# Second loop of a graph network kernel: destination rows picked by one float32 product per tile instead of three bf16 ones

### What is the reference?

```python
src, dst = (edge_index[0], edge_index[1])
em = jnp.concatenate([x[src], x[dst]], axis=-1)
em = jax.nn.relu(layer_norm(em @ msg_w + msg_b, msg_g, msg_beta))
em = em * edge_weights[:, None]
msgs = jax.ops.segment_sum(em, dst, num_segments=num_nodes)
```

### What was edited?

In the second loop the window is no longer split. The one-hot matrix is written as float32, into two buffers of its own, one of them the room of the bf16 one; a tile takes one float32 product with the loaded window itself. The split's two ScalarE and two VectorE operations per chunk go. TensorE waits for the window's load where it waited for the split, and SyncE loads the destinations and the window of chunk k+2 only when the last product of chunk k is done, where it waited for chunk k's split.

```diff
+        hot = [oht_room, take(CH)]
...
                         if n == 0:
+                            sp.wait_ge(s.split, k + 1)
+                            settle(sp)
                             sp.wait_ge(s.mask, nth(k + 1, 0))
                         else:
+                            sp.wait_ge(s.m, nth(k, NB))
+                            settle(sp)
                             sp.wait_ge(s.rel, k + 1)
                         settle(sp)
                         c = load_pair(n, s, k + 2, v)
...
                 if b == 0:
                     pe.wait_ge(s.oh, k + 1)
-                    pe.wait_ge(s.split, k + 1)
+                    pe.wait_ge(s.win[v], turns(s, k, v, 2, 16, last))
...
-                    for p in range(3):
-                        i = nc.tensor.matmul(msg_bank[b][:, j * P:(j + 1) * P], oht[0:W, v, t * P:(t + 1) * P], dws[0:W, v, p, :],
-                                             start=False, stop=(t == t1 - 1 and p == 2), skip_group_check=True)
+                    i = nc.tensor.matmul(msg_bank[b][:, j * P:(j + 1) * P], hot[v][0:W, t * P:(t + 1) * P], dwin[0:W, v, :],
+                                         start=False, stop=(t == t1 - 1), skip_group_check=True)
...
-                    if b == 0 and there(k, -1, end):
-                        split_high(msg, k + 1, (u + 1) % U)
-                    if b == 2 and there(k, -1, end):
-                        split_mid(msg, k + 1, (u + 1) % U)
...
-                    dve.tensor_scalar(oht[0:W, v, :], dstb[0:W, v, :], node_id[0:W, v:v + 1], None, ALU.is_equal).then_inc(s.oh, 1)
+                    dve.tensor_scalar(hot[v][0:W, :], dstb[0:W, v, :], node_id[0:W, v:v + 1], None, ALU.is_equal).then_inc(s.oh, 1)
...
                         if b == 1:
-                            split_rest(msg, k + 1, (u + 1) % U)
                             one_hot(msg, k + 1, (u + 1) % U)
...
                         if b == 3:
-                            split_low(msg, k + 1, (u + 1) % U)
                             msg_prob(k + 1, (u + 1) % U, 1)
```

More of the change, by code:

```diff
@@ L175, in gnn_layers @@
         dstb = take(CH).bitcast(I16).rearrange("p (u e) -> p u e", u=2)
-        oht = take(CH).bitcast(BF16).rearrange("p (u e) -> p u e", u=2)
+        oht_room = take(CH)
+        oht = oht_room.bitcast(BF16).rearrange("p (u e) -> p u e", u=2)
         dws = take(3 * D).bitcast(BF16).rearrange("p (u s f) -> p u s f", u=2, s=3)
@@ L542, in slot @@
                         settle(sp)
-                        sp.wait_ge(s.split, k + 1)
-                        settle(sp)
                         if n == 0:
+                            sp.wait_ge(s.split, k + 1)
+                            settle(sp)
                             sp.wait_ge(s.mask, nth(k + 1, 0))
                         else:
+                            sp.wait_ge(s.m, nth(k, NB))
+                            settle(sp)
                             sp.wait_ge(s.rel, k + 1)
@@ L1270, in _ @@
                     raw_features(1, RAW_FEATURES.index(g))
-            split_high(msg, 0, 0)
-            split_mid(msg, 0, 0)
             all_pairs(act, msg_slot, last, 1)
@@ L1814, in _ @@
             msg_relative(0, 0)
-            split_rest(msg, 0, 0)
             one_hot(msg, 0, 0)
-            split_low(msg, 0, 0)
             msg_prob(0, 0, 0)
```

### What did one profiled run look like?

How to read it: one execution, slowest core, us unless ns; L and a number is a source line. 1 busy time by engine, 2 the same in 40 slices (tenths; PEclk the granted TensorE clock), 3 DMA queues, 4 the chain that set the end, 5 groups by cost and what they waited for, 6 DMA issues and landing times.

```text
span 3060.2 us, 45012 instructions
## 1 busy us (share of the span) xinstructions
PE 1868.9 (61%) x10001; PEld 1385.8 (45%) x10064; DVE 1536.2 (50%) x5042; ACT 1033.6 (34%) x3847; POOL 1614.3 (53%) x1709
## 2 busy tenths in 40 slices
PE   5466776666677666666645555565555655655655
PEld 4244554454455445454533444444444444444444
DVE  7344444444454444456654454455445445445456
ACT  5133333333333333334432333233333323323235
POOL 5555565656565666640445545545555555555530
PEclk8788889889888988998777777777767777777778
DMA  8322222222222223225422222222222222222213
GB/s 213 113 69 74 74 70 75 76 69 76 75 76 75 71 75 76 75 63 135 123 57 62 65 60 72 64 60 69 66 61 69 65 61 68 66 62 68 66 51 89
DMA packets 222657, 233.58 MB, mean 76 GB/s; under 512 B 116266, under 2 KB 166332, under 8 KB 222533
## 3 DMA queue, kind: packets, MB, share of 16 engines
q0 software_dynamic: 55168, 114.83, 15.0%
q1 hardware_dynamic: 165958, 117.37, 14.0%
q10 hardware_dynamic: 1472, 0.73, 0.1%
HBM read 196.29 MB, written 36.46 MB: 76 GB/s over the span
## 4 chain that ended last, share of the span: by engine, by line
PE 29%; issue 26%; another core or an unknown queue 24%; DVE 10%; ACT 8%; DMA 1%; ACTq 1%; SPq 0%; DVEq 0%
PE psum L961 7%; PE psum L943 7%; PE psum L948 5%; ACT room L1184 3%; ACT room L1175 3%; PE psum L870 2%; DVE room L1759 2%; PE psum L835 2%; PE psum L842 2%; DVE room L1783 2%; PE psum L852 1%; ACT room L1166 1%; DVE room L1769 1%; PE psum L770 1%
## 5 line engine op out<-in xcount | busy, mean ns | idle before, releaser
L695 POOL DMA_INDIRECT room<-src_table,rec x1638 | 1561.5, 953 | 1219.4 <-issue 448.1
L1234 ACT ACTIVATE room<-psum 128x128 f32<-128x128 f32 x832 | 219.2, 275 | 978.1 <-DVE room L1769 821.9
L1769 DVE TENSOR_TENSOR room<-psum,msg_g 128x384 f32<-128x384 f32 (+1 forms) x256 | 150.3, 587 | 725.6 <-remote 557.2
L870 PE MATMUL psum<-room 128*125 128x128 f32 x1664 | 285.1, 317 | 344.5 <-ACT room L1184 320.2
L961 PE MATMUL psum<-room 128*125 128x128 f32 x1664 | 354.3, 363 | 188.9 <-issue 172.1
L1583 DVE TENSOR_TENSOR room<-psum,room 128x384 f32<-128x384 f32 (+1 forms) x256 | 151.3, 591 | 622.6 <-ACT room L1166 502.6
L943 PE MATMUL psum<-room,ident 128*128 128x384 f32 (+1 forms) x512 | 331.1, 739 | 214.9 <-issue 180.0
L961 PEld LDWEIGHTS psum<-room 128*125 128x125 f32 x1664 | 308.6, 266 | 256.1 <-issue 236.8
L870 PEld LDWEIGHTS psum<-room 128*125 128x125 f32 x1664 | 240.3, 219 | 382.9 <-ACT room L1184 349.0
L948 PE MATMUL psum<-room 125*128 125x128 bf16 x2496 | 273.1, 267 | 217.3 <-issue 217.0
L1166 ACT ACTIVATE room<-psum 128x384 f32<-128x384 f32 (+1 forms) x256 | 131.7, 514 | 809.7 <-remote 582.2
(11 more groups left out here) (223 smaller groups left out, 2235.8 us busy)
## 6 DMA issues: line engine op xcount, KB each, us to landing
room<-dst_perm SPq DMA_DIRECT2D x128, 416.0 KB
room<-src_table,rec POOLq DMA_INDIRECT x1638
room<-dst_table SPq DMA_DIRECT2D x128, 64.0 KB
src_table<-rows SPq DMA_DIRECT2D x24, 224.0 KB
dst_table<-rows SPq DMA_DIRECT2D x24, 224.0 KB
st_in<-state SPq DMA_DIRECT2D x64, 65.5 KB
st_in<-state SPq DMA_DIRECT2D x64, 64.0 KB
state<-st_out SPq DMA_DIRECT2D x64, 64.0 KB
```

What stands on the lines that cost most here:

```text
L695: pool.indirect_dma_start(out=xg[:, u, t * P:(t + 1) * P], out_offset=None, in_=table[:, :], in_offset=bass.IndirectOffsetOnAxis(ap=rec[:, ...
L870: i = nc.tensor.matmul(sum_bank[u % 2][0:W, 0:D], prob[:, c, t - t0, 0:W], xg[:, u, t * P:(t + 1) * P], start=(t == 0), stop=(t == T - 1), ...
L1234: i = nc.scalar.activation(sq[:, j * P:(j + 1) * P], msg_bank[b][:, j * P:(j + 1) * P], ACT.Square, accum_out=var_e[:, c, j:j + 1])
```

### How fast was the old version?

| | |
|---|---|
| time, median of 3 | 3077.92 us |
| profiled execution | 3061.96 us, its span 3060.2 us |
| TensorE (PE) busy, whole span | 1868.9 us (61%) |
| VectorE (DVE) busy | 1536.2 us (50%) |
| GpSimd (POOL) busy | 1614.3 us (53%) |
| ScalarE (ACT) busy | 1033.6 us (34%) |
| PE busy, 1700 to 2950 us (second loop) | 728.25 of 1250.00 us, granted clock 0.72 |

### Faster or slower?

The edit saved 3.4% of the run time.

The changed kernel takes 2969.26 us, the median of 10 runs (2950.12 to 2994.88), against 3072.83 us for the kernel before on the same chip. The ratio is 0.9655, with a 95% interval from 0.9618 to 0.9692.

A forecast was written before the change was run, and what follows sets the result against it. The prediction held that VectorE's late split holds back TensorE's next chunk. Net 1.8 us regained per chunk, times 64, is about 115 us; less a little for other waits, it gave 2970 us, between 2890 and 3080.

The forecast's parts named there:

- The first term, the regained start: TensorE's wait for the split ahead of each chunk's first product, 3.1 us per chunk; most of it was to come back.
- The second term, the price of float32: On TensorE, thirteen float32 products per chunk at the sums' pace, 5.6 us against 4.3 for 39 bf16: 1.3 us more.
- The load order: On SyncE, loads for chunk k+2 wait for chunk k's last product, slip some 2 us and hold back the state store.
- The one-hot and the split's operations: On VectorE, the one-hot's 653 ns may double as a float32 write, two subtractions go; little of it on the path.

### Why the time was right and two terms of its sum were not

The forecast was 2970 us and the change measured 2969.26 us, a ratio of 0.9655. The sum behind it had two terms, 3.1 us per chunk regained at TensorE's start and 1.3 us lost to slower float32 products. Neither held as it was put. That their difference, 1.8 us, met the measured 1.7 us per chunk was luck: faster was rightly forecast, for a reason that is only half of the cause.

**The main cause.** The change does two things that help only together: it lets TensorE start a chunk without the split, and it picks the destination rows with 52 TensorE instructions per chunk (weight load and product; a float32 product counts as two pairs) instead of 78. The runs, as ratios to the kernel before:

| start of the chunk | instructions for the destination rows | ratio | second blocks begun inside a burst | mean gap between bursts, us |
|---|---|---|---|---|
| held by the split | 78 (three bf16) | 1 | 0 of 35 | 7.0 |
| split a block earlier | 78 (three bf16) | 1.0039 | 0 of 34 | 7.3 |
| held by a like operation | 52 (float32) | 0.9953 | 0 of 35 | 6.8 |
| free | 78 (three bf16) | 0.992 | 1 of 35 | 6.5 |
| free | 52 (two bf16) | 0.9675 | 37 of 37 | 5.4 |
| free | 52 (float32, the change) | 0.9655 | 36 of 37 | 4.8 |
| free | 104 (float32 twice) | 1.0173 | 0 of 33 | 8.1 |

A burst is GpSimd's 13 gathers of a chunk, and the last two columns are counted from the timelines of 2000 to 2800 us; why they matter is told below. In the two rows with a free start and bf16 products the split is left out, so the products use old parts. In the row held by a like operation the start is held for longer than before the change (165.3 us of 800, against 108.9), so its ratio may be somewhat too high. With a free start, the step from 78 to 52 instructions alone is worth 0.992 - 0.9675 = 2.45% of the time, some 75 us. It is the count, not the work: the two bf16 products kept TensorE busy 102.2 us in 800 us, the float32 ones 170.7 us, and both kernels take the same time. Nor does TensorE's granted clock order the runs: it was 0.72 before, 0.74 with the two bf16 products, 0.80 in the change, and 0.76 with the float32 products twice, which was slower than before.

**The first term, the regained start.** "Most of the 3.1 us back" was read from one gap of TensorE, 108.9 us in 800 us, of which the profile put only 10.3 us down to VectorE's last part of the split and 94.6 us to nothing that it shows. With the split written a block earlier and three products kept, that gap halved and the kernel took 3082.26 us, no less than before. With the split left out altogether, and three products, it took 0.8% less, 25 us, where 3.1 us a chunk would be 200. The step that failed was to take the gap nearest to the change for the gap that sets the chunk. What sets it is the cycle of the gathers. GpSimd gathers 13 tiles in a burst of 16 to 17 us. In its later part the other engines crawl. SyncE's steps take 0.7 us each from some 5 to 7 us into the burst until about 2 us after it. In a burst that began at 2411.19, TensorE's bf16 products stood 2 to 3 us apart from 2422.85 on, and a block that TensorE had multiplied at 2420.44 was taken up by VectorE at 2429.94, 2.8 us after the last gather. So a chunk whose second block is not through early in the burst ends only after it. Before the change that was so in every chunk of the 800 us. SyncE then waits for that chunk, 3.5 us ahead of its state store, and loads the indices of the next burst later, 4.6 us after the burst's end (median) where the change shows 2.2. In the change the second block ran 4.8 us into the burst, SyncE's store waited 0.5 us, and the chunk fell from 22.9 to 21.2 us; the burst itself stayed at 16.0 to 16.5 us, and the gap to the next fell from 7.0 to 4.8. With the free start and 78 instructions, the block waited for the burst's end as before; with 52, bf16 or float32, it came at 4.8 us.

That the gathers set the pace is shown by a run that left out 6 of 13 of them: one execution took 2523.98 us, against 3050.01 for the kernel before, with a chunk of 15 us. That the free start and the count decide together is measured, and so is that the second block's place goes with them. How 26 more instructions make the block miss its place is read from the traces and not shown by a run of its own.

**The second term, the price of float32.** It was set at 1.3 us per chunk by the pace of the sums in the kernel before, 5.6 us against 4.3. The product measured 170.7/37.75 = 4.5 us, 0.2 more than the bf16 ones, at a granted clock that had risen from 0.72 to 0.80; the sums themselves fell to 189.2/37.75 = 5.0 us. At one clock, 0.69, the float32 product took 180.6/35.1 = 5.1 us (in the run with the held start) and the three bf16 ones 145.3/35.8 = 4.1 us (in the run with the free start), so 1.0 us more: as a price in busy time the estimate was near, and at the higher clock of the change most of it is gone. And the sign was wrong: the swap that was booked as a cost made most of the gain. Busy time misled here. The Trainium skill, "Trainium Kernel Development and Optimization", Performance Expectations, says that matmul busy time is a bad metric of how close a kernel is to its roofline, because matmuls are pipelined. This case's trace agrees in so far as 102.2 and 170.7 us of it go with one and the same time; the reason that the page gives was not tested here.

**The load order.** Feared was a slip of some 2 us that holds back the state store. The store came earlier, not later: 2.1 us into the burst instead of 5.2 (medians). But the destination numbers did become a limit: VectorE waits 148.9/37.75 = 3.9 us per chunk for them, since SyncE, by the order of its steps, comes to load them only after its slow walk through the burst. It is no simple floor: with one load per chunk taken from SyncE that wait went, VectorE waited for TensorE instead, and the kernel's ratio was 0.981, 1.6% above the change's. Its second blocks began inside a burst in 21 of 36 chunks only.

**The one-hot and the split's operations.** The one-hot went from 653 to 1138 ns, as expected off the path: the run with two bf16 products had the short one and took the same time.

### What carries over to other kernels?

Where one engine's bursts slow all others, place in the burst counts for more than busy time: look where in the burst each chunk's steps fall, and which step misses the fast part. A wait that a change removes is worth its length only if the engine behind it can use the time; change one half of a double change at a time to see whether the halves help alone. Counting an engine's instructions in such a stretch can tell more than adding up their durations.

### What did the runs show of the hardware?

Late in a burst of GpSimd's gathers the other engines' instructions come slowly, even those that move no data. In the chain of work of the changed kernel, SyncE's steps (start, length, line) stand 0.7 us each from 5 to 7 us into a burst:

```profile
2406.75 0.72 issue
2407.46 0.70 SPq L534
2408.18 0.70 SPq L534
...
2411.03 0.71 SPq L368
...
2418.33 0.39 SPq L404
```

L368 is only a step of a wait on a semaphore. The burst of that chunk ran from 2399.58 to 2415.82 us. With 7 gathers in place of 13, the same walk of SyncE from store to indices took 10.3 us instead of 16.7. Whether GpSimd's work on the gathers or the moved data slows the others was not tried, nor what the engines share; that stays open.
